# Second attention: fp16 parts of the normalised x made in SBUF at the front of a step and transposed by DMA

## The diff under test

In the second attention (`affine`) x is no longer transposed by TensorE. ScalarE casts the normalised x of tile s+2 to fp16 in SBUF as the first instruction of its step, ahead of the exponentials of tile s. VectorE subtracts it from the fp32 tile as its first instruction. One DMA for each tile, issued by SyncE, then transposes both parts (128 x 512 fp16) into the buffer that the score matmuls read. TensorE waits for that DMA before the scores. The first attention is as before.

```diff
--- before.py
+++ after.py
@@ -495,6 +495,9 @@
                 ot_done = sem(name + "_values_copied")
                 out_done = sem(name + "_projected")
             per = 2 if affine else 1
+            if affine:
+                x16 = view(region_b, vw_word + B * J * D, [2, 2, D], F16)
+                xT_moved = [sem(name + f"_x_moved_{q}") for q in range(2)]
             sync_before, gpsimd_before, scalar_before, tensor_before, vector_before, scalar_ramp, tensor_ramp, vector_ramp = (
                 *before, *[lambda eng, s: None] * 3)[:8]
             nothing = ({}, lambda: None)
@@ -539,6 +542,12 @@
                         w1_loads(sp)
                     else:
                         ffn_loads(sp)
+                        for t in range(T):
+                            sp.wait_ge(xlo_done, t + 1)
+                            wait(sp, sc_done, 3 * (t - 1))
+                            sp.dma_start(xT[:, t % 2].rearrange("p a c n -> p (a c) n"),
+                                         x16[:, t % 2].rearrange("p a d -> p (a d)"),
+                                         transpose=True).then_inc(xT_moved[t % 2], 16)
                     sync_after(sp)
 
                 @block.vector
@@ -573,6 +582,11 @@
 
                     def step(s, par, pair):
                         odd = 1 - par
+                        if affine and ok(s + 2):
+                            t = s + 2
+                            dve.wait_ge(xhi_done, t + 1)
+                            nc.vector.tensor_tensor(x16[:, par, 1, :], xnb[:, par, :], x16[:, par, 0, :],
+                                                    ALU.subtract).then_inc(xlo_done, 1)
                         if ok(s - 3) and layer == 0:
                             t = s - 3
                             dve.wait_ge(pv_done, t + 1)
@@ -626,7 +640,7 @@
                         if ok(s + 3):
                             t = s + 3
                             dve.wait_ge(rstd_done, t + 1)
-                            wait(dve, tx_done, t - 1)
+                            wait(dve, xlo_done if affine else tx_done, t - 1)
                             nc.vector.tensor_scalar(xnb[:, odd, :], tile(t), mv[:, odd, 0:1], rstd[:, odd, 0:1],
                                                     ALU.subtract, ALU.mult).then_inc(xn_done, 1)
                         if combine and ok(s + 5):
@@ -637,7 +651,7 @@
                             nc.vector.reciprocal(srec[:, par, :], ssum[:, par, :]).then_inc(rec_done, 1)
                         if ok(s + 1):
                             scaled_maxima(s + 1, odd, 2, 3)
-                        if ok(s + 2):
+                        if ok(s + 2) and not affine:
                             t = s + 2
                             dve.wait_ge(xhi_done, t + 1)
                             nc.vector.tensor_tensor(xT[:, par, 1], pX, xT[:, par, 0], ALU.subtract).then_inc(xlo_done, 1)
@@ -653,6 +667,11 @@
                 @block.scalar
                 def _(act):
                     def step(s, par, pair):
+                        if affine and ok(s + 2):
+                            t = s + 2
+                            act.wait_ge(xin_done, per * (t + 1))
+                            wait(act, xT_moved[par], 16 * (pair + 1))
+                            nc.scalar.copy(x16[:, par, 0, :], xnb[:, par, :]).then_inc(xhi_done, 1)
                         if ok(s):
                             wait(act, tp_done, s - 1)
                             for h in range(H):
@@ -756,10 +775,13 @@
                                     n += 1
                         last.then_inc(sc_done, 1)
 
-                    def step(s, par, b1, b2):
+                    def step(s, par, pair, b1, b2):
                         odd = 1 - par
                         if ok(s + 1):
-                            pe.wait_ge(xlo_done, s + 2)
+                            if affine:
+                                pe.wait_ge(xT_moved[odd], 16 * (pair + par) + 16)
+                            else:
+                                pe.wait_ge(xlo_done, s + 2)
                             scores(s + 1, odd, 0, b1)
                             scores(s + 1, odd, 1, b1)
                         if ok(s - 3) and layer == 0:
@@ -779,9 +801,9 @@
                             last.then_inc(tp_done, 1)
                         if ok(s + 1):
                             scores(s + 1, odd, 2, b1)
-                        if ok(s + 2):
+                        if ok(s + 2) and not affine:
                             t = s + 2
-                            pe.wait_ge(xin_done if affine else xn_done, per * (t + 1))
+                            pe.wait_ge(xn_done, t + 1)
                             wait(pe, xlo_done, t)
                             for c in range(C):
                                 last = nc.tensor.transpose(pX[:, c, :], xnb[:, par, c * P:(c + 1) * P], ident[:])
@@ -827,10 +849,10 @@
                             n = (n + 1) // 2
                             with pe.Fori(0, n) as i:
                                 for k in range(2):
-                                    step(2 * i + (s + k), (s + k) % 2, *batches(s))
+                                    step(2 * i + (s + k), (s + k) % 2, i + (s + k) // 2, *batches(s))
                             s += 2 * n
                         else:
-                            step(s, s % 2, *batches(s))
+                            step(s, s % 2, s // 2, *batches(s))
                             tensor_ramp(pe, s)
                             if s in tail:
                                 tail[s]()
```

## What the kernel has to compute

```python
x = x + tanh(g_xattn[0]) * L0_xattn(_layernorm(x), ctx, ...)     # 16 heads of 16
x = x + tanh(g_ffn[0])   * L0_ffn(_layernorm(x), ...)            # 8 experts, top 2
x = x + tanh(g_xattn[1]) * L1_xattn(_layernorm(x), ctx, ...)     # the change acts here
x = x + tanh(g_ffn[1])   * L1_ffn(_layernorm(x), ...)            # low rank

def L1_xattn(x, context, ln_gamma, ln_beta, w_q, w_kv, w_out, b_out, gate):
    xn = layernorm(x) * ln_gamma + ln_beta
    q = (xn @ w_q).reshape(B, SQ, 16, 64)
    k, v = split(context @ w_kv)                                 # (B, 77, 16, 64) each
    attn = softmax(einsum('bqhd,bkhd->bhqk', q * 64 ** -0.5, k))
    out = einsum('bhqk,bkhd->bqhd', attn, v).reshape(B, SQ, 1024)
    return (out @ w_out + b_out) * tanh(gate[0])
```

## The kernel as it stood

| | |
|---|---|
| median of 3 runs | 1224.05 us (1217.31 to 1229.98) |
| the profiled execution's own time | 1213.31 us |
| its span in the profile | 1211.6 us |
| TensorE (PE) busy | 1095.3 us, 90% |
| VectorE (DVE) busy | 785.2 us, 65% |
| ScalarE (ACT) busy | 666.7 us, 55% |
| GpSimd (POOL) busy | 539.7 us, 45% |
| busy from 860 to 920 us (inside the second attention) | PE 59.96, DVE 49.97, ACT 49.16, POOL 54.82 us |
| granted TensorE clock there | 1.00 |

### One profiled run, no edit

The page is one execution under the profiler, slowest core; times in us unless marked ns, Lnnn a source line. Parts: engine busy times, 40 slices in busy tenths (PEclk is TensorE's granted clock), DMA queues, the critical chain, the costliest instruction groups (busy, mean ns, idle before and its releaser), DMA issues. The chain is left out here.

```text
span 1211.6 us, 28665 instructions
## 1 busy us (share of the span) xinstructions
PE 1095.3 (90%) x8582; PEld 849.0 (70%) x8583; DVE 785.2 (65%) x1661; ACT 666.7 (55%) x2278; POOL 539.7 (45%) x631
## 2 busy tenths in 40 slices
PE   7688888858779999999999999997999999978898
PEld 3466666645468888888888888784677777755443
DVE  5788888767847554444554544364788888874653
ACT  4888888835335333333333332354888888764453
POOL 5577777666032222221222220326999999731100
PEclk9899999979789999999999999998999999999999
DMA  5440000035333442222222331302111111000112
GB/s 179 147 134 1 1 1 1 1 110 201 108 109 80 108 98 78 65 77 75 78 74 74 78 71 49 120 9 66 36 36 35 32 33 33 19 1 1 35 35 70
DMA packets 93527, 77.48 MB, mean 64 GB/s; under 512 B 49108, under 2 KB 84048, under 8 KB 93329
## 3 DMA queue, kind: packets, MB, share of 16 engines
q1 hardware_dynamic: 86641, 57.93, 16.7%
q0 software_dynamic: 6816, 18.62, 5.6%
HBM read 47.69 MB, written 18.61 MB: 55 GB/s over the span
## 5 line engine op out<-in xcount | busy, mean ns | idle before, releaser
L1450 ACT ACTIVATE work<-banks,b_cols 128x256 f32<-128x256 f32 x312 | 130.7, 470 | 274.9 <-PE banks L1383 274.1
L665 ACT ACTIVATE work<-banks,nmax 128x77 f32<-128x77 f32 x1024 | 271.8, 382 | 0.6 <-issue 0.3
L1402 PE MATMUL banks<-region_b,work 128*128 x1872 | 223.3, 273 | 0.0
L1402 PEld LDWEIGHTS banks<-region_b,work 128*128 128x128 f16 x1872 | 182.3, 98 | 22.0
L1466 DVE CAST work<-work 128x512 f16<-128x512 f32 x156 | 69.6, 446 | 185.5 <-ACT work L1450 185.5
L722 POOL TENSOR_TENSOR work<-work,srec 128x1232 f32<-128x1232 f32 x64 | 143.9, 2249 | 57.0 <-DVE srec L637 32.2
L550 DVE TENSOR_REDUCE smax<-banks 128x6 f32<-128x462 f32 (+1 forms) x192 | 111.7, 584 | 60.1 <-PE banks L753 55.5
L1358 POOL COPY idx_ring<-slot_token 128x2 int32<-128x2 int32 x39 | 7.9, 203 | 291.5 <-issue 237.9
L665 ACT ACTIVATION_READ_ACCUMULATOR work<-banks,nmax 128x1 f32 x512 | 132.1, 259 | 0.0
L753 PE MATMUL banks<-region_a,work 128*128 128x462 f16 (+1 forms) x576 | 116.0, 346 | 12.8 <-ACT work L665 8.7
L1383 PE MATMUL banks<-work,region_a 128*128 128x256 f16 x960 | 116.2, 275 | 9.6 <-DMA work<-work 9.6
(11 more groups left out here) (238 smaller groups left out, 1797.5 us busy)
## 6 DMA issues: line engine op xcount, KB each, us to landing
ys<-work SPq DMA_DIRECT2D x39, 256.0 KB, 2.3
region_a<-in_L_ffn_W SPq DMA_DIRECT2D x31, 256.0 KB, 2.8
region_b<-in_L_ffn_W SPq DMA_DIRECT2D x7, 1024.0 KB, 7.2
x_res<-in_x SPq DMA_DIRECT2D x4, 1024.0 KB, 11.9
xs<-region_b SPq DMA_DIRECT2D x8, 512.0 KB, 3.2
out<-x_res SPq DMA_DIRECT2D x8, 512.0 KB, 2.9
wkv_early<-in_L_xattn_w_kv SPq DMA_DIRECT2D x6, 256.0 KB, 4.1
work<-xs,idx_ring POOLq DMA_INDIRECT x78, 2.9
```

What stands on the lines that cost most here:

```text
L665: nc.scalar.activation(S[:, par, h * SK:(h + 1) * SK], pS[:, b, at:at + SK], ACT.Exp, bias=nmax[:, par, h:h + 1], scale=softmax_scale, **s ...
L1402: last = nc.tensor.matmul(pY[:, s, :], hh[:, b, ph, k, s * P:(s + 1) * P], wB[:, bass.ds(e, 1), o:o + D].rearrange("p a m -> p (a m)"), st ...
L1450: nc.scalar.activation(hf[:, b % 2, k * TT:(k + 1) * TT], banks[:, b, k * TT:(k + 1) * TT], ACT.Gelu, bias=b1f[:, bass.ds(e * FC + (2 * b ...
```

## Forecast, written ahead of the run

The prediction took a closed loop from cast through exponentials, reciprocal, division and beta to bound the second attention: about 11.9 us a step against 7.9. Over 29 steps, 29 x 4.0 = 116 us, so 1224 + 116 = 1340 us, range 1305 to 1375.

## On the chip

The kernel now needs 19.4% more time.

The changed kernel takes 1462.07 us (median of 4 runs, 1453.9 to 1465.51) against 1226.69 us for the kernel before (4 runs). The ratio is 1.194, 95% interval 1.188 to 1.200: 235 us slower. The direction was as forecast. The size was not: 116 us were forecast, and the time lies 87 us above the end of the range.

The account below looks back on a forecast made before the run.

Parts of the forecast that it names:

- The exponentials can't start before those of the tile before have gone through reciprocal, division and beta: Second attention: ScalarE's early cast needs gamma and beta behind the previous tile's division, closing a loop of about 11.9 us against 7.9.
- GpSimd's gathers fit beside the exponentials: GpSimd in the second attention's loop: the gathers run alongside the exponentials, so the loop sum has no term for them.
- The predicted loop: Step of the second attention: 7.16 us to end of reciprocal, 4.29 division to beta, 0.37 cast, few handoffs; about 11.9 us.
- First exponential to end of reciprocal, 7.16 us: Loop term read from the kernel before; VectorE does the next tile's maxima ahead of the reciprocal.
- would lengthen the scores inside the loop: Second attention: a TensorE with idle time that is granted a lower clock would take longer over the scores; no size given.
- 29 steps hold the loop: Second attention: some 29 steps each grow by 4.0 us, 116 us in all.
- hidden: The transposing DMA has more than one long step between low part and scores; were it longer, time would exceed the range.
- TensorE's saving: Two transposes of x removed, 0.4 us a step, at best 13 us; if it alone counted, about 1215 us.
- 0.7 us a step: Loop of the second attention: a reciprocal that comes sooner on a quieter chip would take some 0.7 us off each step.

## Review

### Why the prediction had the direction right and the size wrong

**The main cause.** In the changed kernel the cast of tile s+2 stands ahead of the exponentials of tile s on ScalarE, and waits for gamma and beta, which GpSimd applies in its step s-1 behind the division of tile s-1. So every step is a full chain through three engines, one tile at a time, where ScalarE had run almost a step ahead. The kernel before with only this wait added, and no DMA transpose, took 1432.04 us against 1229.09 us. The whole change takes 1462.07 us. With cast and subtraction put back late and the DMA kept the kernel took 1279.39 us. In the changed kernel ScalarE stood idle ahead of the cast for 204.2 us, until GpSimd had applied beta.

**"The exponentials can't start before those of the tile before have gone through reciprocal, division and beta": right.** That is the chain in the trace, turn by turn.

**"GpSimd's gathers fit beside the exponentials": wrong, and the step that failed.** The predicted loop was 11.9 us. One of the shortest turns in the changed kernel is 15.0 us (reciprocal: of the softmax sums; division: by them; beta: of the layer norm):

| term | predicted, us | one turn of the changed kernel, us |
|---|---|---|
| cast, to the first exponential | 0.37 | 1009.74 - 1009.43 = 0.31 |
| first exponential to end of reciprocal | 7.16 | 1016.83 - 1009.74 = 7.09 |
| statistics' first instruction, two gathers, power | 0 | 1020.13 - 1016.83 = 3.30 |
| division to end of beta | 4.29 | 1024.41 - 1020.13 = 4.28 |
| handoffs | 0.1 | 0.03 |
| sum | 11.9 | 15.01 |

The gathers of expert rows need nothing from this chain. But GpSimd takes its list in order, and the instruction ahead of them waits for statistics that VectorE finishes at 1016.37, behind the maxima of the next tile. So they start just as the reciprocal is done, and stand before the division. The prediction looked at what each instruction needs, not at what the instruction ahead of it in the list waits for. In the kernel before GpSimd was nearly always busy, so that wait showed as 0.16 us or nothing. The same instruction there:

```profile
965.46 0.19 POOL L710 TENSOR_TENSOR rstd<-mv,small 128x1 f32<-128x1 f32 x1 [0.16 <-POOL idx_now L694]
```

With the gathers issued behind the division the changed kernel took 1405.78 us, 56 us less. By the trace they hold GpSimd for 2.9 us (1016.70 to 1019.57), or 75 us in 26 steps. Some 23 of these were lost again, by an estimate: one VectorE instruction then ran into the division, 1.79 us instead of 0.48, and division to end of beta took 5.18 us instead of 4.28. The changed kernel itself agrees: its three steps without gathers take 12.5 to 13.3 us, near the forecast.

**First exponential to end of reciprocal, 7.16 us: the number right by luck.** Two changes cancelled, as the last section shows: the maxima over the second bank of scores started 0.66 us later, behind slower scores, and from their start to the reciprocal's end it took 1.19 us instead of 1.92, with a less busy GpSimd.

**A lower clock "would lengthen the scores inside the loop": named, and left out of the sum.** Two consecutive steps of the changed kernel, as stretches (PE and the other engines busy, then clock):

```profile
1009.40:1024.40 15.00, 9.02 (x58) 6.11 (x58) 6.04 (x14) 6.56 (x34) 7.12 (x10) 0.89 0.10 26
1024.40:1040.40 16.00, 10.03 (x58) 6.50 (x58) 6.03 (x14) 6.56 (x34) 7.29 (x11) 0.79 0.10 26
```

In the second the scores of two banks take longer, and they stand ahead of the maxima and the reciprocal (the scores, and the maxima over their second bank, in one turn and the next):

```profile
1011.74 3.87 PE L772 MATMUL banks<-region_a,work 128*128 128x462 f16 x12 [5.80 <-ACT work L684]
...
1015.64 0.64 DVE L559 TENSOR_REDUCE smax<-banks 128x6 f32<-128x462 f32 x1 [0.74 <-PE banks L772]
...
1026.76 4.80 PE L772 MATMUL banks<-region_a,work 128*128 128x462 f16 x12 [6.00 <-ACT work L684]
...
1031.60 0.64 DVE L559 TENSOR_REDUCE smax<-banks 128x6 f32<-128x462 f32 x1 [1.67 <-PE banks L772]
```

The stretches of these scores alone, with the clock as the third number from the end:

```profile
1011.70:1015.70 4.00, 3.96 (x15) 1.87 (x16) 1.42 (x4) 3.05 (x20) 0.00 (x0) 0.65 0.12 24
1026.70:1031.60 4.90, 4.84 (x14) 2.11 (x15) 1.38 (x5) 3.07 (x20) 0.00 (x0) 0.50 0.10 20
```

0.50 is the lower of TensorE's two levels, 1.2 GHz, all through the scores. In both turns TensorE had stood idle for about 6 us ahead of them. In the kernel before, at 1.00, they took 2.59 us.

The start of these maxima moves from 6.21 us after the cast (1015.64 - 1009.43) to 7.16 us (1031.60 - 1024.44), and the step from 15.0 to 16.0 us. The mean of 25 steps in the middle of the stage is 15.78 us, so beyond the 15.0 us the clock accounts for some 0.8 us a step, or about 19 us in 25 steps, by an estimate. Even the shorter turn has scores at a lowered clock. This is read from steps at different clocks in one trace; no run held the clock fixed, so its share is not shown.

**"29 steps hold the loop": right.** From the first exponential of the first tile to that of the 30th, 29 steps, the trace grew by 214 us, where 116 were forecast. Most of these steps grew from 7.8 us to 15.8. Of the other 98 us the time ahead of the division explains 25 x 3.3 = 83 and the clock about 19, by the estimates above. The whole span grew by 240.5 us: 25 more lie ahead of the first exponential and 1 behind.

**The DMA "hidden": right in the steps, wrong for the first tile.** It lands 2.4 us after its issue (median of 32), and the early subtraction leaves it over a step. With the casts put back late it is exposed, and the steps take 9.1 us against 7.8. But the first one was issued at 834.42, 12.24 us after its data were ready, as nine loads of weights stand ahead of it in SyncE's list, and TensorE stood idle 17.99 us for it. The first exponential started at 849.92 instead of 824.79, the 25 us named above. With the wait alone and no DMA it started at 830.55, with the DMA and no early wait at 842.40, so most of the 25 us are the DMA's. No run issued it ahead of the loads. The prediction had no term for this. The Trainium skill, page "Advanced Engine Details and Errata", section "X-Bar Transpose (TRN2)", says that transposing DMAs are as fast as regular ones. The trace does not disagree, but at these sizes it shows no rate: the stores of 256 KB to `ys` land in 2.3 us, the transposes of 128 KB in 2.4.

**TensorE's saving: worth nothing here.** 64 transposes of x are gone, but from 860 to 1280 us TensorE was busy for 254.66 of 420 us, with time to spare for them.

### What to carry to other kernels

When an instruction moves to the front of an engine's list, follow its wait back around all engines to its own last turn. If the path closes within one step, the step is the sum of that path, however idle the engines are. When such a loop is summed, take every instruction that stands ahead of a member in its engine's list, with what the first of them waits for. That goes for a DMA queue too: what matters is when its turn comes, not only when its data are ready. An engine that was full before hides such waits, and a new loop uncovers them. The cheapest test is the added wait alone, in the old kernel.

### What the runs showed of the hardware

Two kinds of VectorE instructions that work on SBUF alone were held up beside GpSimd's. First GpSimd's division and VectorE's L573, which adds a gathered row to x, in the changed kernel with the gathers issued behind the division. Then three lines of the kernel before (scores of two banks, the maxima over the second, the scaling of 12 maxima), and the scaling in the changed one:

```profile
1000.87 2.24 POOL L739 TENSOR_TENSOR work<-work,srec 128x1232 f32<-128x1232 f32 x1
...
1001.56 1.83 DVE L573 SCALAR_TENSOR_TENSOR x_res<-wkv_early,topw,x_res 128x256 f32 x1
```

```profile
968.96 2.59 PE L753 MATMUL banks<-region_a,work 128*128 128x462 f16 x12
...
971.58 0.64 DVE L550 TENSOR_REDUCE smax<-banks 128x6 f32<-128x462 f32 x1 [0.61 <-PE banks L753]
...
972.33 1.02 DVE L557 TENSOR_SCALAR nmax<-smax 128x12 f32<-128x12 f32 x1
```

```profile
1016.39 0.17 DVE L566 TENSOR_SCALAR nmax<-smax 128x12 f32<-128x12 f32 x1
```

L573 ends at 1003.39, just behind the division (1003.11); beside the gathers it takes 0.48 us. The scaling of 12 maxima takes 1.02 us where GpSimd applies beta (972.60 to 973.31), and 0.17 us where GpSimd is idle but for its last 0.05 us. The maximum over 308 columns reads PSUM and kept its 0.48 us beside the division. The statistics over 256 columns have one input in SBUF and took 0.42 us beside the division in the kernel before (969.85). The Trainium skill, page "SBUF — State Buffer", section "SBUF: two separate sides", describes a port pair that VectorE and GpSimd share and hold for a whole instruction, taken on VectorE's side by instructions with two SBUF inputs or in a two-port mode. L573, with two SBUF inputs, agrees with that: it started 0.69 us into the division and ended 0.28 us behind it. The prediction had named 0.7 us a step that an earlier reciprocal on a quieter chip might take off. At the scaling of the maxima the time was there (from the start of the maxima over the second bank to the end of the reciprocal 1.19 us instead of 1.92), but the reciprocal came no sooner: those maxima started 5.90 us after the first exponential (1015.64 - 1009.74), where it had been 5.24 us (971.58 - 966.34), as the scores of two banks took 3.87 us instead of 2.59 us at the lower clock.
